# Attention context computed token-major, with the exponentials as weights and the softmax sums in a 129th column

## The diff under test

The context is accumulated token-major. Each exponential tile is used as four weight matrices of 128 keys by 128 queries, and the values stream against each of them, with a 129th column that holds 2.0; that column of the result is twice the softmax sum of its query. A slot's four results of 129 columns stand in two PSUM banks, two in each, and both banks serve every slot. ScalarE copies the four sums and then the context (to bf16) out of the two banks, four transposes on TensorE turn the context feature-major into a bank of the pool that the other groups use, and VectorE multiplies the gates straight from that bank. The reciprocal of twice the sum, on 128x4 elements, is applied as the scalar of the output addition, where 0.5 stood before. GpSimd's additions, the f32 matmul, the ones matmuls, the Ln and Exp on the sums and VectorE's scaling of the context are gone. The gate product is placed at round 1 of the next slot, where it was at round 4. Value buffers have rows of 129, and the first four normalized tiles of the middle block pass through bank 3.

```diff
-        early = [p for p in placed if p[0] < 2]
-        middle = [p for p in placed if 2 <= p[0] < 4]
-        late = [p for p in placed if p[0] >= 4]
-        placed = early + [(2, ("den", n - 1))] + middle + [(4, ("ctx", n - 1))] + late
+        placed = ([p for p in placed if p[0] < 1] + [(1, ("turn", n - 1))] + [p for p in placed if p[0] >= 1])
+    if n == 1:
+        placed.append((0, ("twos", 1)))
...
-    yield ("den", NSL - 1)
-    yield ("ctx", NSL - 1)
+    yield ("turn", NSL - 1)
...
     banks = {}
-    narrow = 0
-    for group in ([g for k in range(4) for g in prologue_groups(k)] + lead_groups()
-                  + [g for n in range(SUMMED) for _, g in slot_groups(n)]):
-        if group[0] not in ("ctx", "gate"):
-            banks[group] = len(banks) % 4
-    for group in [g for n in range(SUMMED, NSL) for _, g in slot_groups(n)] + list(final_groups()):
-        if group[0] == "den" and group[1] >= SUMMED:
-            banks[group] = 2 + group[1] % 2
-        elif group[0] == "o" and group[1] == NSL - 1:
+    turn = 0
+    for n, group in ([(0, g) for k in range(4) for g in prologue_groups(k)] + [(0, g) for g in lead_groups()]
+                     + [(n, g) for n in range(NSL) for _, g in slot_groups(n)]):
+        if group[0] not in ("twos", "gate", "ln"):
+            banks[group] = turn
+            turn = (turn + 1) % (4 if n < NSL - 1 else 3)
+    for group in final_groups():
+        if group[0] == "turn":
+            banks[group] = 4
+        elif group[1] == NSL - 1:
             banks[group] = 2 + group[2] % 2
-        elif group[0] not in ("ctx", "ln"):
-            banks[group] = narrow % 2
-            narrow += 1
+        else:
+            banks[group] = group[2] % 2
     return banks
...
-        VH = sb("VH", 128, T, BF16)
-        U1 = sb("U1", 128, T, F32)
+        VH = sb("VH", 128, NT * 129, BF16)
+        U1 = sb("U1", 128, T + 8, F32)
...
-        PBB = [psr(f"pbb{i}", 128, 1024, BF16) for i in range(2)]
+        PBT = psr("pbt", 128, 2048, BF16)
+        PBB = [PBT[:, i * 1024:(i + 1) * 1024] for i in range(2)]
...
+        BCTX = PBT[:, :].bitcast(F32)
+
+        def CTXT(n):
+            return GOTM[:, (n % 2) * 512:(n % 2 + 1) * 512]
+
+        def SUMS(n):
+            return LNS[:, 48 + 4 * (n % 2):52 + 4 * (n % 2)]
+
+        def RC(n):
+            return RCS[:, 4 * (n % 3):4 * (n % 3) + 4]
...
-            def add_exponentials(f, n, t2):
-                r = SL(f, n) * NT + t2
-                acc = DEN[n % 2][:, 0:512]
-                gp.wait_ge(S.es, r + 1)
-                if t2 == 1:
-                    gp.wait_ge(S.dn_ps, SL(f, n) - 1)
-                    if n == 1:
-                        gp.wait_ge(S.ogate, f + 1)
-                    S.den.on(gp.e.tensor_tensor(acc, ES(r - 1), ES(r), ALU.add))
-                else:
-                    gp.wait_ge(S.den, den_count(f, n, t2) - 1)
-                    S.den.on(gp.e.tensor_tensor(acc, acc, ES(r), ALU.add))
...
-            def denominators(f, n):
-                if n >= SUMMED:
-                    return
-                b = BANK["den", n]
-                pe.wait_ge(S.const_in, 5)
-                pe.wait_ge(S.den, den_count(f, n, 15))
+            def turn_context(f, n):
+                b = BANK["turn", n]
+                m = SL(f, n)
+                pe.wait_ge(S.cs, m + 1)
                 pe.wait_bank(freed, b)
-                S.dn_ps.on(mm(PSB[b], ONESF[:, :], DEN[n % 2][:, 0:512], True, True))
-                freed[b] = (S.lden, SL(f, n) + 1)
+                for tl in range(4):
+                    last = pe.e.transpose(PSB[b].bitcast(BF16)[:, tl * 128:(tl + 1) * 128],
+                                          CTXT(n)[:, tl * 128:(tl + 1) * 128], IDT[:, :])
+                S.tt_ps.on(last)
+                freed[b] = (S.gctx, m * 4 + 4)
...
+                pe.wait_ge(S.twos, 2 * f + 1 + min(h, 1))
                 if t2 == 0:
-                    pe.wait_bank(freed, ("t", n % 2))
-                last = mm(BCTX[n % 2], VHB(h)[:, t2 * 128:(t2 + 1) * 128], ES(r), t2 == 0, t2 == NT - 1)
+                    pe.wait_bank(freed, ("t", 0))
+                    pe.wait_bank(freed, ("t", 1))
+                for tl in range(4):
+                    c0 = (tl // 2) * 512 + (tl % 2) * 129
+                    last = mm(BCTX[:, c0:c0 + 129], ES(r)[:, tl * 128:(tl + 1) * 128],
+                              VHB(h)[:, t2 * 129:(t2 + 1) * 129], t2 == 0 and tl % 2 == 0, t2 == NT - 1)
                 if t2 == NT - 1:
                     S.ctx_ps.on(last)
-                    freed[("t", n % 2)] = (S.cs, SL(f, n) + 1)
-
-            def add_column_sums(f, r):
-                n, t2 = r // NT, r % NT
-                b = BANK["den", n]
-                if t2 == 0:
-                    pe.wait_bank(freed, b)
-                last = mm(PSB[b], ONESB[:, :], ES(r), t2 == 0, t2 == NT - 1)
-                if t2 == NT - 1:
-                    S.dn_ps.on(last)
-                    freed[b] = (S.lden, SL(f, n) + 1)
...
-            def reciprocal_denominators(f, n):
-                act.wait_ge(S.dn_ps, SL(f, n) + 1)
-                act.wait_ge(S.cs, SL(f, n))
-                S.lden.on(act.e.activation(RDEN, PSB[BANK["den", n]], AF.Ln))
-                act.wait_ge(S.lden, SL(f, n) + 1)
-                S.rden.on(act.e.activation(RDEN, RDEN, AF.Exp, scale=-1.0))
+            def keep_context(f, n):
+                m = SL(f, n)
+                ctx = BCTX.rearrange("p (k c) -> p k c", k=2)[:, :, 0:258].rearrange("p k (t c) -> p k t c", c=129)
+                act.wait_ge(S.ctx_ps, m + 1)
+                act.wait_ge(S.rc, m - 1)
+                S.sums.on(act.e.copy(SUMS(n).rearrange("p (k t o) -> p k t o", k=2, o=1), ctx[:, :, :, 128:129]))
+                act.wait_ge(S.tt_ps, m - 1)
+                S.cs.on(act.e.copy(CTXT(n).rearrange("p (k t c) -> p k t c", k=2, c=128), ctx[:, :, :, 0:128]))
...
+                        if t2 == 2 and n > 0:
+                            keep_context(f, n - 1)
                         act.wait_ge(S.s_ps, r + 1)
-                        if n < SUMMED and t2 >= 4:
-                            act.wait_ge(S.den, den_count(f, n, max(1, t2 - 4)))
-                        elif n == 0:
-                            act.wait_ge(S.den, den_count(f, 0, 0))
-                        elif n <= SUMMED and t2 < 4:
-                            act.wait_ge(S.den, den_count(f, n - 1, t2 + 12))
                         S.es.on(act.e.activation(ES(r), BS[r % 2], AF.Exp, scale=SCALE_FFN))
-                        if t2 == 4 and n > 0:
-                            reciprocal_denominators(f, n - 1)
...
-                dve.wait_ge(S.rden, m + 1)
-                dve.wait_ge(S.ctx_ps, m + 1)
-                dve.wait_ge(S.gctx, m * 4)
-                S.cs.on(v.tensor_tensor(CTXN[:, :], BCTX[n % 2], RDEN, ALU.mult))
...
                         GBC.rearrange("p (x t) -> p x t", x=E)[:, :, c], ALU.mult))
 
             def out_add(f, n, j):
                 ti, dh = (n % 4) * 4 + j // 2, j % 2
                 dve.wait_ge(S.o_ps, SL(f, n) * 8 + j + 1)
+                dve.wait_ge(S.rc, SL(f, n) + 1)
                 x = X[:, ti * D + dh * 512:ti * D + (dh + 1) * 512]
-                S.o_ev.on(v.scalar_tensor_tensor(x, PSB[BANK["o", n, j]], 0.5, x, ALU.mult, ALU.add))
+                S.o_ev.on(v.scalar_tensor_tensor(x, PSB[BANK["o", n, j]], RC(n)[:, j // 2:j // 2 + 1], x,
+                                                 ALU.mult, ALU.add))
+
+            def twos(h):
+                S.twos.on(v.memset(VHB(h).rearrange("p (t c) -> p t c", c=129)[:, :, 128:129], 2.0))
```

More of the change, by code:

```diff
@@ L63 @@
     "gt_ps", "gt_ev", "qk_ps", "qk_ev", "qk0_ev", "v_ps", "vacc", "vh", "s_ps", "es", "ctx_ps",
-    "den", "dn_ps", "lden", "rden", "cs", "gctx", "o_ps", "o_ev",
+    "twos", "sums", "cs", "tt_ps", "rc", "gctx", "o_ps", "o_ev",
     "g1_ps", "g1_ev", "kp_ps", "qp_ps", "vp_ps", "gp_ps", "pq_ev", "vev",
@@ L105 @@
 NSL = H * 4
-SUMMED = NSL - 4
 def prologue_groups(g):
@@ L207 @@
 }
-HAND_PE = ("o5 o6 o7 O0 g0 O1 k0 O2 k1 O3 t4 O4 q0 t5 O5 q1 t6 O6 t7 O7 t8 v0 t9 v1 t10 g1 t11 g2 "
+HAND_PE = ("o5 o6 T0 o7 O0 g0 O1 k0 O2 k1 O3 t4 O4 q0 t5 O5 q1 t6 O6 t7 O7 t8 v0 t9 v1 t10 g1 t11 g2 "
            "t12 t13 t14 t15 g3").split()
-HAND_DVE = ("h1 o5 o6 o7 c s8 O0 g0 s9 O1 s10 O2 s11 v2 O3 k0 p4 O4 s12 k1 p5 O5 h2 s13 p6 O6 s14 p7 O7 "
+HAND_DVE = ("h1 o5 o6 c o7 s8 O0 g0 s9 O1 s10 O2 s11 v2 O3 k0 p4 O4 s12 k1 p5 O5 h2 s13 p6 O6 s14 p7 O7 "
             "s15 v3 p8 h3 p9 p10 e0 g1 p11 e1 q0 q1 g2 p12 p13 p14 p15 g3").split()
@@ L230, in build_program @@
     inp("ident", [128, 128], BF16); inp("triu", [128, 128], BF16)
-    inp("onesb", [128, 128], BF16); inp("onesf", [128, 128], F32)
+    inp("onesb", [128, 128], BF16)
     gsc = nc.dram_tensor("gsc", [2 * 4 * 64, 512], BF16)
@@ L261, in build_program @@
         LNS = sb("LNS", 128, 64, F32)
+        RCS = sb("RCS", 128, 12, F32)
         IDT = sb("IDT", 128, 128, BF16)
```

(97 more changed lines are left out.)

## What the kernel has to compute

```python
gate_v = _get_sel_gate(x, sel_v_w, rs)      # top 2 of 8 experts for each head and token
gate_o = _get_sel_gate(x, sel_o_w, rs)
q = jnp.einsum('bsd,hpd->bhsp', x, q_w.reshape(H, P, D))      # H = 8 heads, P = 128, D = 1024
k = jnp.einsum('bsd,hpd->bhsp', x, k_w.reshape(H, P, D))
xv = jnp.einsum('bsd,hedp->bshep', x, v_w.reshape(H, E, D, P))
v = jnp.einsum('bshep,bshe->bhsp', xv, gate_v)
att = jax.nn.softmax(jnp.einsum('bhqp,bhkp->bhqk', q, k) * SCALE, axis=-1)
ctx = jnp.einsum('bhqk,bhkp->bqhp', att, v)
weighted = ctx[:, :, :, None, :] * gate_o[..., None]
out = jnp.einsum('bshep,hepd->bsd', weighted, o_w.reshape(H, E, P, D))
...
x = x + 0.5 * _L0_ffn_ref(_layernorm(x, axis=-1), ...)
x = x + _L0_attn_ref(_layernorm(x, axis=-1), ...)
x = x + 0.5 * _L0_ffn_ref(_layernorm(x, axis=-1), ...)
```

## The kernel as it stood

| what | value |
|---|---|
| three timed runs | 2992.57, 3159.92 and 3011.09 us (median 3011.09) |
| profiled execution | 2992.87 us, span of the slowest core 2991.3 us |
| cores | 2987.5 to 2991.3 us, granted TensorE clock 0.989 to 0.990 |
| TensorE matmul | 2876.8 us busy (96%), 14460 matmuls |
| VectorE | 1737.1 us (58%) |
| ScalarE | 918.7 us (31%) |
| GpSimd | 1383.3 us (46%) |
| TensorE busy from 160 to 700 us | 534.57 of 540 us |
| TensorE busy from 1800 to 2300 us | 495.35 of 500 us |
| chain of waits | PE 82%, DVE 10%, issue 5% |

### Profiler output for the unedited kernel

How to read it: one execution, slowest core, us unless ns; L and a number is a source line. 1 busy time by engine, 2 the same in 40 slices (tenths; PEclk the granted TensorE clock), 3 DMA queues, 4 the chain that set the end, 5 groups by cost and what they waited for, 6 DMA issues and landing times.

```text
span 2991.3 us, 48811 instructions; the slowest of 8 cores (2987.5 to 2991.3 us)
## 1 busy us (share of the span) xinstructions
PE 2876.8 (96%) x14460; PEld 1356.7 (45%) x14460; DVE 1737.1 (58%) x3889; ACT 918.7 (31%) x1489; POOL 1383.3 (46%) x1506
## 2 busy tenths in 40 slices
PE   6799999999999999998999889999999999999998
PEld 5344444444444444445665534444444444444443
DVE  5865656565555556456776686565555555555533
ACT  4122222222222222344663412222222222222232
POOL 1555556555556564500201065555556565555420
PEclk8999999999999999999999999999999999999999
DMA  7242323232323230630313034223323232323133
GB/s 158 49 64 56 62 55 64 55 62 54 58 47 62 54 64 29 94 70 1 39 21 40 6 60 70 57 45 59 61 55 62 57 62 55 63 43 55 33 67 141
DMA packets 147807, 172.69 MB, mean 58 GB/s; under 512 B 61920, under 2 KB 135264, under 8 KB 139360
## 3 DMA queue, kind: packets, MB, share of 16 engines
q0 software_dynamic: 132224, 84.98, 23.1%
q10 hardware_dynamic: 14464, 81.44, 7.4%
q1 hardware_dynamic: 864, 3.15, 0.4%
HBM read 245.54 MB, written 8.91 MB: 85 GB/s over the span
## 4 chain that ended last, share of the span: by engine, by line
PE 82%; DVE 10%; issue 5%; ACT 1%; DMA 1%; ACTq 1%; DVEq 0%; POOL 0%; POOLq 0%
PE psp L616 68%; PE psb L616 7%; PE pbb L616 6%; DVE ARN L1278 2%; DVE VACC L1263 2%; DVE CTXN L1272 1%; ACTq L1131 1%; DVE VH L1265 1%; PE pbb L629 0%; DVE ARN L1420 0%; ACT QH L1105 0%; DVE VACC L1260 0%; DMA WA<-wk_t 0%; DVE VACC L1156 0%; ACTq L1128 0%
## 5 line engine op out<-in xcount | busy, mean ns | idle before, releaser
L1287 DVE SCALAR_TENSOR_TENSOR X<-psp,X 128x512 f32<-128x512 f32 x512 | 352.5, 688 | 590.9 <-PE psp L616 590.5
L1041 ACT ACTIVATE CTXH<-psb 128x512 bf16<-128x512 f32 x512 | 305.6, 597 | 1001.9 <-PE psb L616 996.2
L1041 ACT ACTIVATE EXPT<-psb 128x512 bf16<-128x512 f32 x512 | 305.4, 597 | 786.8 <-PE psb L616 784.2
L616 PE MATMUL psp<-WB,ARN 128*128 128x512 bf16 x1792 | 421.0, 381 | 12.3 <-DVE ARN L1278 7.8
L616 PE MATMUL psp<-WA,XN 128*128 128x512 bf16 (+1 forms) x2048 | 417.1, 353 | 13.9 <-DVE VACC L1263 13.7
L1263 DVE SCALAR_TENSOR_TENSOR VACC<-psp,GTM,VACC 128x128 f32<-128x128 f32 x1536 | 419.5, 341 | 2.6 <-DVE VACC L1263 1.8
L547 POOL TENSOR_TENSOR SCR<-SCR,CTXH 128x512 f32<-128x512 f32 x224 | 271.4, 1212 | 273.0 <-ACT CTXH L1041 272.0
L616 PE MATMUL psp<-ARN 128*128 128x512 bf16 x1536 | 363.2, 380 | 10.2 <-DVE VACC L1263 5.0
L1260 DVE TENSOR_SCALAR VACC<-psp,GTM 128x128 f32<-128x128 f32 x512 | 173.0, 347 | 343.8 <-PE psp L616 331.9
L547 POOL TENSOR_TENSOR SC<-SC,CTXH 128x512 f32<-128x512 f32 x224 | 264.6, 1181 | 208.2 <-ACT CTXH L1041 207.8
L616 PE MATMUL psp<-ARN,XN 128*128 128x512 bf16 x1280 | 300.7, 382 | 13.4 <-DVE VACC L1263 13.4
(11 more groups left out here) (158 smaller groups left out, 3129.2 us busy)
## 6 DMA issues: line engine op xcount, KB each, us to landing
ARN<-gsc ACTq DMA_DIRECT2D x64, 1024.0 KB, 6.2
WA<-fv POOLq DMA_DIRECT2D x96, 128.0 KB, 3.1
WB<-fo POOLq DMA_DIRECT2D x96, 128.0 KB, 3.1
ARN<-fo POOLq DMA_DIRECT2D x96, 128.0 KB, 3.1
ARN<-fv POOLq DMA_DIRECT2D x80, 128.0 KB, 3.1
WB<-fv POOLq DMA_DIRECT2D x80, 128.0 KB, 3.1
WA<-fo POOLq DMA_DIRECT2D x64, 128.0 KB, 3.1
y<-X ACTq DMA_DIRECT2D x16, 512.0 KB, 6.0
```

The lines of the kernel that those rows point to most:

```text
L616: return pe.e.matmul(out, lhsT, rhs, start=start, stop=stop, skip_group_check=True)
L1041: S.es.on(act.e.activation(ES(r), BS[r % 2], AF.Exp, scale=SCALE_FFN))
L1287: S.o_ev.on(v.scalar_tensor_tensor(x, PSB[BANK["o", n, j]], 0.5, x, ALU.mult, ALU.add))
```

## Forecast, written ahead of the run

The prediction took TensorE to bound both SwitchHead blocks and summed its time: -76 us removed, +9 context rounds, +14 turns, +8 new waits, -45 us on 2992.87, giving 2948 us. It forecast 2950 us, range 2922 to 2990.

## Timing with the edit

The kernel now needs 3.4% less time.

Four timed runs of the changed kernel have a median of 2903.69 us. Its ratio to the kernel before is 0.9658, with a 95% interval of 0.9611 to 0.9705; in later sessions the kernel before took 2992.3 to 2992.6 us, and against that the changed kernel is 89 us faster. The profiled execution took 2902.91 us. Its page begins with

What follows compares the result with a forecast made beforehand.

Steps and rivals of the forecast that it cites:

- a change within 2%: Whole kernel: chance 0.64 that the time stays within 2%, beside 0.30 for faster and 0.06 for slower by over 2%.
- 8 us of new waiting: TensorE in the SwitchHead blocks: allowance for all new waits on PSUM banks and on ScalarE, 8 us added.
- The step that failed: Both SwitchHead blocks: TensorE bounds them, so work taken from GpSimd, ScalarE and VectorE gives nothing by itself.
- an f32 matmul with ones: Softmax denominators on TensorE: 112 records at 429 ns (592 recorded, 163 taken off), 48 us removed.
- The 128 matmuls of ones: Last heads, TensorE: 128 ones matmuls at 0.216 us each, 28 us removed.
- four short matmuls for one long one: Context rounds: four matmuls of 129 columns take 0.225 us for 0.216; 1024 rounds add about 9 us.
- 64 turns: Turning the context on TensorE: 64 turns of four transposes at 0.225 us each add 14 us.
- 76 us away and 23 us added: TensorE's work: f32 matmuls 48 and ones matmuls 28 us removed; context rounds 9 and turns 14 us added.
- the two banks that ScalarE has to free: Next slot's context waits for two ScalarE copies, about 1 us; a 1.7 us group in round 0 mostly covers this.
- the turned bank: Four gate products hold it 4.1 us while VectorE evicts nothing else; three 1.7 us groups with their rounds just cover it.
- rounds without a group: Last heads: these rounds fall to 0.44 us on TensorE, under ScalarE's 0.60 us.

## Afterwards

### Why the prediction missed half of the gain

The prediction forecast 2950 us, within 2922 to 2990 us, and gave 0.64 to a change within 2%. The time is 2903.7 us against 2992.6, a gain of 89 us where 45 had been forecast.

About half of it, 46 us, is work that TensorE no longer does, which was foreseen. The other half, 44 us of the 90 us between the two profiled spans, is waiting that went away, where the prediction had 8 us of new waiting.

**Main cause of the missed half: GpSimd's additions no longer slow VectorE.** The kernel before had 840 additions of 128x512 on GpSimd, 1.15 to 1.21 us each. While they ran, VectorE's operations with both large operands in SBUF took longer: the gate products 1021 ns on average instead of 686, the value additions 544 instead of 330. VectorE then freed PSUM banks late, and TensorE, which sets the time, waited. With 14 of every 15 additions and the waits for them left out, the kernel before ran in 2951.7 us, 41 us faster, and TensorE's waits on the value accumulation fell from 40.5 to 13.1 us. That is nearly the whole of the 44 us that the forecast missed.

**The step that failed** is the sentence that work taken from GpSimd, ScalarE and VectorE gives nothing by itself, because TensorE was busy for 534.57 of 540 us in the block's middle. It weighed the engines by their own queues and left out that GpSimd and VectorE slow one another. The hint was in the trace of the kernel before: the gate product had a mean of 1021 ns and, by its source line, a median of 692 with a maximum of 2051. A group whose mean is far above its median is not at its own speed. The share of 99% also hid losses: it counts the first 0.163 us of every wait as busy, and it leaves out the start of each block, where TensorE waited 10.1 us in one piece while VectorE made the value gates. Two operations there took 2.6 us beside the additions and take 0.69 us in the changed kernel.

The Trainium skill, "SBUF — State Buffer", section "Who interferes with whom", states that a VectorE instruction with two SBUF inputs contends with a GpSimd instruction that reads SBUF, while one with at most one SBUF input does not, outside certain modes that use two ports. The runs agree on both halves for the large operations. With the same additions running, the gate product took 1083 ns with both inputs in SBUF and 674 ns with one of them in PSUM; the value accumulation, with one large input from PSUM, stayed at 340 to 343 ns throughout. The number of inputs isn't everything, though: an operation of 128x64 f32 with a single SBUF input, among the value gates, took 0.20 us without additions and 1.08 us beside one.

**TensorE's own work: the prices of what went were right, the whole was a few us too high.** Taken away: an f32 matmul with ones, 56 times. With a bf16 matmul in its place the kernel before ran 36 us faster, as the difference of 0.642 us each gives; so the whole of it was worth 48 us. The 128 matmuls of ones, at 0.216 us, are worth 28 us by estimate; no run takes them out alone. Added: four short matmuls for one long one cost 0.228 us for 0.216 in each of 1024 rounds (12 us, where 9 had been priced), and 64 turns cost 0.22 us each (14 us). The prediction had 76 us away and 23 us added, 53 us net; these prices give 50 us, and the trace about 46 us, once the waiting in the 57.0 us of shorter busy time is taken out. The few us between them stay open.

**The new waits were mis-sized, in kind more than in sum.** The prediction allowed 8 us: for the two banks that ScalarE has to free, for the turned bank, and for rounds without a group. In the slots these nearly vanished: from 160 to 700 us TensorE was busy for 539.92 us of 540. The gate products hold the turned bank for 2.5 us, not for the 4.1 us that the slowed ones would have needed. One wait of 5.2 us came from elsewhere: in the last slot of the first block the gate products stand earlier in VectorE's order and wait for TensorE, the statistics of the next normalization come after them, ScalarE's normalization waits for these, and the exponentials stand behind it.

**Place and operand matter for what is kept.** The earlier place is not the source of the gain but guards it: with turn and products in round 4 instead of 1 the changed kernel took 2915.4 to 2917.1 us, with 42 waits of 28.3 us together on the value accumulation instead of 6 of 12.9. The likely reason is that the product now holds a bank that the value groups want. And the gates' context in PSUM would have kept most of the gain even beside the additions: with the additions put back, the changed kernel took 2915.0 us, but 2946.3 us (one run) when the products read an SBUF copy. So the change removes the collision twice over, by leaving the additions out and by moving an input to PSUM. What each is worth depends on the other: the additions cost 41 us in the kernel before, 45 us in the changed one with products from SBUF and 11 us with products from PSUM. The kernel before with its products reading PSUM was not run.

**The account.** Removed: 48 us of f32 matmuls, 28 us of ones matmuls and 41 us of waiting caused by the additions. Added: 12 us of context matmuls, 14 us of turns and one wait of 5 us. That makes 86 us, against 89 us measured. The parts overlap by a few us that this study did not separate: one addition of 15 was still in the 41 us run.

### What to carry to other kernels

Before the work of an idle-looking engine is called free, compare mean, median and maximum of VectorE's groups, and look at what GpSimd does beside the long ones: here 15 additions in most slots, on an engine busy for 46%, cost a TensorE-bound kernel 41 us. If such work has to stay, give VectorE's large two-input operations one input from PSUM, and place them where the bank that they hold isn't wanted. A layout that moves a reduction into an extra column of an existing matmul takes its additions off every other engine; here the short matmuls with their own weight loads cost about 6% more than the long one (0.228 us for 0.216).

### What was not expected of the hardware

- Exponentials as weights: four loads and matmuls of 128x129 in 0.22 to 0.23 us, nearly at the pace of one of 512 columns (0.216 us).
- A bf16 product of 128x1024 took the same time with one input in PSUM (681 ns) as with both in SBUF (686 ns) when GpSimd was quiet; with GpSimd's additions beside it 674 and 1083 ns.
- A single product was stretched up to 2051 ns, by 1.36 us over the mean of 686 ns without additions; that is more than the 1.15 to 1.21 us of one addition.
